# Transformer layer on eight cores: first four V tiles built by pieces of Wv, and a VectorE reordering in the layer norm

**Profile.** One profiled execution on the slowest core, in us unless ns is written; L12 is line 12 of the kernel. 1 busy time (PEld: TensorE's weight loads), 2 busy tenths in 40 slices (PEclk: granted clock), 3 DMA queues, 4 the chain that ended last, 5 costly groups with the idle time before them and its releaser, 6 DMA issues.

```text
span 1791.5 us, 26220 instructions; the slowest of 8 cores (1790.3 to 1791.5 us)
## 1 busy us (share of the span) xinstructions
PE 1771.1 (99%) x8844; PEld 827.2 (46%) x8844; DVE 800.7 (45%) x1273; ACT 401.1 (22%) x596; POOL 440.7 (25%) x483
## 2 busy tenths in 40 slices
PE   8999999999999999999999999999999999999999
PEld 4454444444444444444444444444444444444444
DVE  4734444444444467778722222222232358771001
ACT  3543333333333334321211111111111110000000
POOL 2023444344434446500022222222222211000000
PEclk9999999999999999999999999999999999999999
DMA  9831115111411144583364444575444528589321
GB/s 232 244 51 24 29 30 79 24 28 25 72 24 25 24 77 89 101 206 142 89 100 71 74 82 81 85 121 84 82 71 71 82 46 132 148 138 161 93 79 47
DMA packets 27200, 155.03 MB, mean 87 GB/s; under 512 B 3264, under 2 KB 3520, under 8 KB 12480
## 3 DMA queue, kind: packets, MB, share of 16 engines
q0 software_dynamic: 14832, 118.53, 38.6%
q1 hardware_dynamic: 12096, 34.30, 5.8%
q10 hardware_dynamic: 144, 0.52, 0.1%
HBM read 239.36 MB, written 16.78 MB: 143 GB/s over the span
## 4 chain that ended last, share of the span: by engine, by line
PE 93%; DVE 2%; DMA 1%; ACT 1%; DVEq 1%; issue 1%; POOL 0%; ACTq 0%; POOLq 0%
PE PS L738 33%; PE PS L537 19%; PE PS L773 17%; PE PS L528 10%; PE PS L694 5%; PE PS L663 3%; PE PS L632 2%; PE PS L634 2%; DMA xin<-xt 1%; ACT xhat L815 1%; PE PS L595 1%; PE PS L577 0%; PE PS L679 0%; PE PS L578 0%; DVEq L909 0%
## 5 line engine op out<-in xcount | busy, mean ns | idle before, releaser
L738 PE MATMUL PS<-xqfm,slab 128*128 128x512 bf16 x2816 | 608.9, 379 | 0.9 <-DVE xqfm L1024 0.9
L738 PEld LDWEIGHTS PS<-xqfm,slab 128*128 128x128 bf16 x2816 | 275.3, 98 | 332.6 <-issue 2.0
L537 PE MATMUL PS<-lnx,wqk 128*128 128x512 bf16 x1536 | 352.6, 379 | 1.2 <-ACT vt L795 1.2
L773 PE MATMUL PS<-w2s,arena 128*128 128x512 bf16 x1408 | 304.6, 379 | 0.2 <-DVE sbc L1130 0.2
L1083 DVE TENSOR_TENSOR ut<-PS,rt 128x512 f32<-128x512 f32 x88 | 60.8, 691 | 409.5 <-PE PS L738 409.5
L528 PE MATMUL PS<-wv_sb,lnx 128*128 128x512 bf16 x1024 | 235.0, 379 | 1.8 <-DMA wv_sb<-wv 1.8
L537 PEld LDWEIGHTS PS<-lnx,wqk 128*128 128x128 bf16 x1536 | 149.3, 98 | 172.4 <-issue 1.7
L478 POOL TENSOR_TENSOR sqacc<-sqacc,sq 128x512 f32<-128x512 f32 x86 | 108.3, 1259 | 464.5 <-ACT sq L857 464.5
L773 PEld LDWEIGHTS PS<-w2s,arena 128*128 128x128 bf16 x1408 | 137.8, 98 | 166.7 <-issue 1.4
L418 POOL TENSOR_TENSOR csum<-csum,eb 128x512 f32<-128x512 f32 (+3 forms) x112 | 120.9, 1080 | 234.0 <-ACT eb L836 232.5
L836 ACT ACTIVATE eb<-PS 128x1024 bf16<-128x1024 f32 x192 | 154.5, 807 | 51.4 <-DVE PS L986 44.4
(11 more groups left out here) (118 smaller groups left out, 1215.4 us busy)
## 6 DMA issues: line engine op xcount, KB each, us to landing
slab<-w POOLq DMA_DIRECT2D x44, 1024.0 KB, 9.4
w2s<-w POOLq DMA_DIRECT2D x16, 1408.0 KB, 20.4
wqk<-wqk POOLq DMA_DIRECT2D x16, 1024.0 KB, 10.4
xin<-xt POOLq DMA_DIRECT2D x15, 1024.0 KB, 25.8
wo<-wo POOLq DMA_DIRECT2D x4, 2048.0 KB, 15.7
x1s<-xt SPq DMA_DIRECT2D x8, 1024.0 KB, 5.5
x1sp<-x1s SPq DMA_DIRECT2D x8, 1024.0 KB, 4.1
ot<-x1sp SPq DMA_DIRECT2D x32, 256.0 KB, 7.6
```

The source lines that it names most:

```text
L537: ins = t.matmul(bank(pb), wqk[a % 2][:, w0 + c * 128:w0 + c * 128 + 128], lnx[:, c * T + b * 512:c * T + b * 512 + 512], start=(c == 0), ...
L738: ins = t.matmul(bank(b0 + x), slab[fb % 4][:, x * D + c * 128:x * D + c * 128 + 128], xqfm[:, hf * 8192 + c * 512:hf * 8192 + c * 512 + 512],
L773: ins = t.matmul(bank(b), arena[:, f * TQ + hf * 512 + j * 128:f * TQ + hf * 512 + j * 128 + 128], w2s[slot][:, (f % 11) * 512:(f % 11) * ...
```

**Old kernel.**

- median of 3 runs: 1792.5 us (1792.34 to 1792.58)
- the profiled execution's own time: 1793.26 us
- its span, slowest core: 1791.5 us (cores 1790.3 to 1791.5)
- TensorE busy: 1771.1 us, 99% of the span
- VectorE / ScalarE / GpSimd busy: 45% / 22% / 25%
- granted TensorE clock, 0 to 180 us, each stretch: 1.00
- DMA share, 10 to 80 us: 0.98 to 1.06; 80 to 90 us: 0.09
- evacuation of a V tile by ScalarE (L795): 0.6 us

**Task.**

```python
def attn(x, Wq, Wk, Wv, Wo):          # 4 x 2048 x 2048, 16 heads of 128
    q, k, v = heads(x @ Wq), heads(x @ Wk), heads(x @ Wv)
    scores = einsum('bthd,bshd->bhts', q, k) * tril(ones((T, T)))
    p = softmax(scores / T ** 0.5, axis=-1)
    return einsum('bhts,bshd->bthd', p, v).reshape(B, T, D) @ Wo

def ffn(x, w13, w2, norm_w):          # hidden size 5632
    x1, x3 = split(quant(x) @ w13.T)
    return quant(rmsnorm(square(relu(x1)) * x3, norm_w)) @ w2.T

x = x + attn(layernorm(x), Wq, Wk, Wv, Wo)
x = x + ffn(layernorm(x), w13, w2, norm_w)
```

**Change tried.** The first four V tiles (`SIDE = 4`) are computed side by side in four PSUM banks, piece by piece of Wv: `piece(0, 1)` issues four matmuls for each of the tiles 0 and 1. A quarter of a V tile now waits for half a block's evacuation, where it waited for the whole. The loads of row blocks 2 to 4 move between those of the Wv pieces. V tile 4 comes ahead of the first K and Q tiles. From there on the transposes of the next block are issued five matmuls before the end of a segment, instead of ahead of it. The first 20 tiles rotate over four banks, and the first scores wait until all are evacuated. Of the matmuls on constants, those in the first V tile (18) and before block 1's step (12) go away. VectorE computes the scale of block b ahead of the evacuation of block b-1; for blocks 4 and 5 it evacuates before the moments.

```diff
-PRE = []
-for _b in range(NB):
-    PRE.append([("V", 0, _b)])
-    PRE[_b] += {3: [("K", 0, 0), ("Q", 0, 0)], 7: [("Q", 0, 1)], 11: [("K", 0, 2)]}.get(_b, [])
+SIDE = 4
+PRE = [[], [], [("V", 0, _b) for _b in range(SIDE)], [("V", 0, SIDE)], [("K", 0, 0), ("Q", 0, 0)]]
+for _b in range(SIDE + 1, NB):
+    PRE.append([("V", 0, _b)] + {7: [("Q", 0, 1)], 11: [("K", 0, 2)]}.get(_b, []))
+NPRE = sum(len(_seg) for _seg in PRE)
...
+def pj_bank(n):
+    return n % (4 if n < NPRE else 2)
...
         load_x(1)
-        for q in range(3):
-            load_wv0(q)
         load_x(2)
+        load_wv0(0)
+        load_x(3)
+        load_wv0(1)
+        load_wv0(2)
+        load_x(4)
         load_wv0(3)
-        load_x(3)
-        load_x(4)
         g.dma_start(wqk[0][:], wqk_d[0]).then_inc(d_wqk[0], 16)
...
-            pb = n % 2
-            if n >= 2:
+            pb = pj_bank(n)
+            if n >= NPRE:
                 t.wait_ge(a_pj, CLEARED[TILES[n - 2]])
+            elif n >= 4:
+                t.wait_ge(a_pj, CLEARED[TILES[n - 4]])
             if kind == "V":
                 if a > 0:
                     t.wait_ge(d_wv, 16 * a)
-                else:
-                    t.wait_ge(v_ev, 2 * b + 2)
                 for c in range(DC):
-                    if (a, b, c) == (0, 0, 12):
-                        keep_running(18)
+                    if a == 0 and c % 8 == 0:
+                        t.wait_ge(v_ev, 2 * b + 1 + c // 8)
...
         transposes1(0)
         keep_running(18)
-        n = 0
-        for b in range(NB):
-            if b == 1:
-                keep_running(12)
-            if b + 1 < NB:
-                transposes1(b + 1)
-            for _ in PRE[b]:
+        transposes1(1)
+        first = [project(b) for b in range(SIDE)]
+        def piece(*blocks):
+            for b in blocks:
+                for _ in range(4):
+                    next(first[b])
+        piece(0, 1)
+        transposes1(2)
+        piece(0, 1, 2, 2)
+        transposes1(3)
+        piece(0, 1, 2, 3, 3, 3)
+        piece(0, 1, 2, 3)
+        transposes1(SIDE)
+        n = SIDE
+        for b in range(SIDE, NB):
+            segment = PRE[b] if b > SIDE else PRE[SIDE - 1] + PRE[SIDE]
+            units = sum(UNITS[x[0]] for x in segment)
+            for x in segment:
                 for _u in project(n):
-                    pass
+                    units -= 1
+                    if units == 5 and b + 1 < NB:
+                        transposes1(b + 1)
                 n += 1
...
+        t.wait_ge(a_pj, NPRE)
         scores(0, 0)
...
         for b in range(NB):
+            if b in (SIDE, SIDE + 1):
+                evac_t1(b - 1)
             if b >= 2:
                 v.wait_ge(a_xh, b - 1)
...
                 moments(xin[b % 8], b % 2, lambda e: None).then_inc(v_stat, 1)
-            if b >= 1:
-                evac_t1(b - 1)
             v.wait_ge(a_sd, b + 1)
             shift_scale(b % 2).then_inc(v_rs, 1)
+            if b >= 1 and b not in (SIDE, SIDE + 1):
+                evac_t1(b - 1)
```

**Predicted.** The prediction took arrivals to bound the first 117 us and TensorE the later stages: 8.3 - 1.4 - 0.9 = 6.0 us gained, shaded to 5.5, giving 1787.0 us, between 1784.2 and 1790.2.

**After the run.** The edit hardly moved the run time (-0.34%).

The changed kernel took 1787.02 us in the median, beside 1793.08 us for the kernel before in the same session: a ratio of 0.9966, with a 95% interval of 0.9956 to 0.9976. That is faster by 0.34%, about 6 us.

What follows compares the result with a forecast made beforehand.

Steps and rivals of the forecast that it cites:

- main step: Before the first head, TensorE is held up by arrivals; V tile pieces run while Wv lands, V tile 5 8.3 us sooner.
- The start of V tile 5: Before the heads: block 5 lands at 44.73 us, plus 7.42 and 0.65 us, gives 52.8 us, 8.3 us sooner.
- The give-back of 1.4 us: Block loop up to the last V tile's end: VectorE's ring takes 5.0 us against 4.79 a block, about 1.4 us lost.
- The wait of 0.9 us before the first scores: After the last V tile: TensorE waits for that tile's evacuation before the first scores, about 0.9 us lost.
- The way to a slower kernel: At 19 to 28 us, without 30 fillers TensorE's clock falls to 1.2 GHz: some 9 us, 1796 us; slower given 0.07.
- Later stages keep the gain: After the first scores: later stages are bound by TensorE and keep the 6.0 us, shaded to 5.5.

**Why the prediction was right.**

The prediction gave 1787.0 us and the kernel took 1787.02 us. Its main step was right, its other steps less so. That the totals agree to 0.02 us is luck: the forecast took 5.5 us off 1792.5 us, and the measured gain was 6.06 us from 1793.08 us.

**The main cause.** The first 50 us are bound by what lands, and the change has useful matmuls on hand while it lands, so that less is left to do once row block 5 is there, at 45 us. From its landing to the first scores the slowest core took 72.47 us before and 66.35 us after. Before, V tile 0 alone ran over the four pieces of Wv. The timeline of the kernel before:

```profile
23.07 4.05 PE L583 MATMUL PS<-cnt,onesb 128*128 128x512 bf16 x18
...
25.57 2.47 DVE L903 BATCH_NORM_STATS2 bst<-xin 128x6 f32<-128x512 f32 x4 [9.40 <-DMA xin<-xt]
...
27.98 1.02 PE L528 MATMUL PS<-wv_sb,lnx 128*128 128x512 bf16 x4 [0.87 <-DMA wv_sb<-wv]
...
33.21 3.62 PE L528 MATMUL PS<-wv_sb,lnx 128*128 128x512 bf16 x16
...
38.90 3.62 PE L528 MATMUL PS<-wv_sb,lnx 128*128 128x512 bf16 x16
...
43.70 3.62 PE L528 MATMUL PS<-wv_sb,lnx 128*128 128x512 bf16 x16
```

VectorE waited 9.40 us for row block 2, which came behind three pieces of Wv, and TensorE ran matmuls on constants. All of Wv was there at 28 us, and then V tiles 1, 2 and 3 started one by one at 33.21, 38.90 and 43.70, each behind the transposes of the next block, which TensorE took first and for which it waited until ScalarE had normalized that block. In the changed kernel rows and pieces land in turn, blocks 1 to 3 are ready while Wv lands, and each piece is used for four tiles: the last piece came later, at 36.10 us, but 16 matmuls then finished all four tiles. V tile 5 started at 53.35 us instead of 61.10, and the first scores at 111.40 instead of 117.20. It takes both halves. With the four tiles computed one after the other, and the new order of the loads kept, V tile 5 started at 59.84 us and the kernel took 1793.75 us. With the old order of the loads, and the four tiles side by side, V tile 5 started at 60.64 us and it took 1793.98 us. Both are the time of the kernel before, 1793 us, or a little more.

The eight cores of the profiled execution confirm where the path starts. Row block 5 landed at 42.78 to 45.15 us in the changed kernel (read as the start of VectorE's statistics on it, after a wait for its transfer), but from there to the first scores six cores took 66.33 to 66.35 us, one 66.41 us, and the one where block 6 came 0.63 us late 66.94 us. So the changed kernel is paced by that landing, as the prediction had it. In the kernel before, seven cores took 72.47 to 72.49 us and one 73.35 us. What stood behind the landing there:

```profile
49.13 2.09 ACT L815 ACTIVATE xhat<-xin,cols 128x2048 bf16<-128x2048 f32 x1 [1.20 <-DVE cols L910]
...
51.96 3.61 PE L537 MATMUL PS<-lnx,wqk 128*128 128x512 bf16 x16 [1.19 <-ACT vt L795]
...
55.41 1.06 PE L595 MATMUL PS<-identb,xhat 128*128 128x128 bf16 x16
...
56.30 3.62 PE L528 MATMUL PS<-wv_sb,lnx 128*128 128x512 bf16 x16
```

Q, block 5's transposes and V tile 4 were still to come. Q also waited 1.19 us for its bank, since ScalarE evacuated V tile 3 only after it had normalized block 5 (49.13). This wait was 0.22 to 1.19 us on seven cores, and on the eighth, where the V tiles came later, there was none. So the four banks can account for at most about 1.2 us of what was gained; four banks without the rest of the change were not measured.

**The start of V tile 5, predicted at 52.8 us from the landing of row block 5, two scalings and half a copy.** It was 53.35 us, a gain of 7.75 us where 8.3 were forecast. The block landed at 45.05 us, 0.3 us later than forecast, and the two scalings took 7.36 us until the copy began at 52.41, against 7.42. From the start of the copy to V tile 5 it took 0.94 us instead of 0.65. That it was this copy which let V tile 5 go is seen in two other kernels, in which block 6 came later: with matmuls on constants in the pauses, and with the last four tiles in two banks, TensorE waited 0.62 and 0.75 us for the copy, and V tile 5 started 0.94 us after it as well (52.99 and 53.93, 52.89 and 53.83). Q's last five matmuls, from 52.14 on, were through just ahead, at 53.22 by the 1.08 us that five of them took elsewhere. So this step was right in its mechanism.

**The give-back of 1.4 us, because VectorE's ring (statistics, scale and evacuation in turn) would take 5.0 us a block.** This step failed in its reason. The first turn took 5.15 us, the following ones between V tiles 4.84, and the two after each K or Q tile 4.35 and 4.52. From the transposes of block 6 to those of block 15 it took 49.15 us, against 49.20 before: the ring gave nothing back. With the evacuation ahead of the scale again a turn took 4.80 us, this stretch 49.20 us, and the kernel 1787.35 us: VectorE's order in the loop is neutral. The forecast added the durations of steps that overlap a little (5.00 us against 4.84), and let the K and Q tiles absorb only some of the loss, where they absorbed all. The stretch from V tile 5 to the end of the last V tile did grow, from 56.10 to 57.11 us, but nearly all of it since block 6's transposes (about 0.9 us) now stand in it, where they stood ahead of it. So the sum 7.75 - 1.01 - 0.94 = 5.80 us looks like the forecast's, with a middle term of another kind.

**The wait of 0.9 us before the first scores.** The forecast named no row for this figure; it was 0.94 us and lay on the path. With the last four tiles in two banks, so that the scores need not wait, it took 65.23 to 65.25 us from block 5's landing to the first scores on the five cores where block 6 was in time, 1.1 us less than 66.34 and a little more than the idle time shown, and the time from the scores to the end, averaged over the cores, was 1673.9 us both times.

**The way to a slower kernel, a fall of TensorE's clock without the 30 matmuls on constants, priced at some 9 us.** The fall came, on two cores of the eight. On the slowest, the granted clock was 0.77 at 20 to 25 us and 0.89 at 25 to 30 us, after pauses of 1.38 us (for an evacuation) and 0.58 us (for a normalized block):

```profile
21.00 1.02 PE L536 MATMUL PS<-wv_sb,lnx 128*128 128x512 bf16 x4 [1.38 <-DVE lnx L921]
22.60 1.79 PE L603 MATMUL PS<-identb,xhat 128*128 128x128 bf16 x16 [0.58 <-ACT xhat L840]
```

Part of this stretch ran at the lower level of 1.2 GHz, and 16 transposes took 1.79 us instead of 1.05; with the 16 matmuls behind them, 4.47 us instead of 3.61, that is 1.6 us more. The Trainium skill, "TensorE: Matmul & The Clock Gate", section "What's actually happening", tells of these two levels and says that activity releases the lower one; the trace agrees, 1.00 again from 30 us on. But TensorE still waited 1.20 us for the last piece of Wv at 36.10 us, so the slow matmuls cost nothing. The two cores with the fall took 66.34 and 66.35 us from block 5's landing to the first scores, as the others did. With 13 matmuls on constants put into the pauses the clock stayed at 1.00, the last quarters started at 36.13 us, and the kernel took 1787.01 us. The forecast's condition was met and its price was not paid.

**Later stages keep the gain.** From the first scores to the end of the span it took 1674.3 us before and after on the slowest core, and 1673.9 us on the average of the eight.

What stays open: how much four banks alone, the evacuation of blocks 3 and 4 ahead of the moments, and V tile 4 ahead of K and Q add on their own; none of them was undone alone. Two smaller parts can be told only from the landing of block 5, not by the median: with the transposes ahead of the V tile again it took 66.96 us to the first scores instead of 66.34 (the kernel 1787.43 us), and with VectorE's evacuation ahead of the scale again 66.73 us (1787.35 us).

**What to carry to other kernels.**

Where an early stage waits for weights and rows in the same queue, look at what each landed piece can be used for: let several tiles share each piece in banks of their own, and order the loads so that the rows these tiles need land between the pieces. Undo each half before crediting either, since here each alone gained nothing. A ring of steps on one engine is best read from a trace of the same turn and not added up from the durations, and a slow stretch costs nothing while a later arrival still has to be waited for. Where arrivals differ between cores and executions, measure from the arrival on: here that resolved differences of 0.4 to 1.1 us that the medians did not.

**What the runs showed of the hardware.**

In the changed kernel the granted clock of the slowest core fell although TensorE was busy 3.42 us of the 5 us from 20 to 25 us, with no pause over 1.4 us. Pauses of nearly the same length did not always do it: two other cores of the same execution paused 1.48 and 0.58 us at the same place and stayed at 1.00. With a pause of 9.01 us (the changed kernel with its loads back in the old order) it went to the lower level entirely, in the stretches of that kernel:

```profile
25.00:30.00 5.00, 0.04 (x1) 0.07 (x2) 3.98 (x9) 1.07 (x2) 0.00 (x0) 0.50 0.99 290
30.00:35.00 5.00, 5.00 (x25) 2.84 (x26) 3.04 (x6) 1.62 (x2) 0.53 (x1) 0.53 1.05 257
35.00:40.00 5.00, 4.57 (x34) 2.39 (x32) 2.79 (x7) 2.10 (x1) 0.53 (x1) 1.00 0.97 206
```

Four matmuls that took 1.02 us at 1.00 took 1.86 us there, and the clock came back while TensorE worked without a long pause.
